# Making and taking row maxima of an attention's first group inside the last three projection rounds

## The edit

Units 0 to 5 are made and taken in the last three rounds, a pair in each: TensorE makes the pair after two of the four token tiles of the values' product, VectorE takes it between the keys' bias and the keys' low part. Units 6 and 7 stand where 0 and 1 stood, and the turn of the first group's maxima stands ahead of the last low queries. Units 8 to 13 stay behind the last queries' product. The turns of the next context and tokens, which write the same banks, wait for the reductions.

```diff
--- before.py
+++ after.py
@@ -386,6 +386,7 @@
 UNITS = 2 * TPB
 AHEAD = 2 * UNITS - 2
 COLS = HG * TPB
+ROUNDS_AHEAD = UNITS // 2 - 1
 BLOCK = 32
 
 
@@ -568,9 +569,9 @@
     return last
 
 
-def project_values(e, out, w, src):
+def project_values(e, out, w, src, which=range(TPB)):
     rows = as_tokens(out)
-    for t in range(TPB):
+    for t in which:
         for k in range(KD):
             for px, pw in PASSES:
                 last = e.matmul(rows[:, t, :], src[px][:, k, t * P:(t + 1) * P], w[pw][:, k, :],
@@ -615,6 +616,10 @@
         raw = {"k0": S.w["wk0"], "v0": S.w["wv0"], "q0": S.w["wq0"]}
         w = {j: [sb(f"w_{j}_{p}", [P, KD, D], F32R)[:, :, :] for p in ("hi", "lo")] for j in raw}
         whi, wlo = sem("whi"), sem("wlo")
+
+        def units_ahead(b):
+            first = 2 * (b - B + ROUNDS_AHEAD)
+            return range(first, first + 2)
 
         def k0_bank(b):
             return pJ[(3 * b) % 2]
@@ -661,6 +666,8 @@
             @block.tensor
             def _(e):
                 def turn_context(b):
+                    if b > B - ROUNDS_AHEAD:
+                        e.wait_ge(ahead.taken, 2 * (b - B + ROUNDS_AHEAD) - 1)
                     if b < 2:
                         e.wait_ge(S.ld_c[b], 16)
                     else:
@@ -673,6 +680,8 @@
                     nb.wait(e, b)
                     if b:
                         e.wait_ge(low_h, b)
+                    if b > B - ROUNDS_AHEAD:
+                        e.wait_ge(ahead.taken, 2 * (b - B + ROUNDS_AHEAD))
                     turn(e, S, pH, hn).then_inc(turned_h, 1)
 
                 turn_context(0)
@@ -686,18 +695,23 @@
                         turn_tokens(0)
                     if b:
                         e.wait_ge(q0.low, b * KD)
-                    project_values(e, v0_bank(b), w["v0"], cT).then_inc(v_done, 1)
+                    project_values(e, v0_bank(b), w["v0"], cT, range(KD))
+                    if b >= B - ROUNDS_AHEAD:
+                        e.wait_ge(low_h, b + 1)
+                        for m in units_ahead(b):
+                            ahead.make(e, m)
+                    project_values(e, v0_bank(b), w["v0"], cT, range(KD, TPB)).then_inc(v_done, 1)
                     if b + 1 < B:
                         turn_context(b + 1)
                     e.wait_ge(low_h, b + 1)
                     if b == B - 1:
-                        for m in range(2):
+                        for m in units_ahead(B):
                             ahead.make(e, m)
                     e.wait_ge(k0.taken, (b + 1) * KD)
                     project_heads(e, q0_bank(b), w["q0"], hT).then_inc(q0.done, 1)
                     if b + 1 < B:
                         turn_tokens(b + 1)
-                for m in range(2, AHEAD):
+                for m in range(UNITS, AHEAD):
                     ahead.make(e, m)
 
             @block.gpsimd
@@ -817,17 +831,19 @@
                                                in1=mb[:, :], op0=ALU.add, op1=ALU.mult).then_inc(k0.taken, 1)
                     if b + 2 < B:
                         stats(b + 2)
+                    if b >= B - ROUNDS_AHEAD:
+                        for m in units_ahead(b):
+                            ahead.take(e, m)
                     k0.cut_low(e, b)
                     if b + 1 < B:
                         mask(b + 1)
                         low_context(b + 1)
-                for m in range(2):
+                for m in units_ahead(B):
                     ahead.take(e, m)
+                ahead.turn(e)
                 low_queries(B - 1)
-                for m in range(2, AHEAD):
+                for m in range(UNITS, AHEAD):
                     ahead.take(e, m)
-                    if m == UNITS - 1:
-                        ahead.turn(e)
 
 
 def out_rows(S, b, g):
```

## The computation

```python
def _L0_xattn_ref(query, key, value, mask, wq, bq, wk, bk, wv, bv, wo, bo):
    q = _split_heads(query @ wq.T + bq, B, S)      # query: layernorm of x
    k = _split_heads(key @ wk.T + bk, B, S)        # key, value: the context
    v = _split_heads(value @ wv.T + bv, B, S)
    scores = jnp.einsum('bhqd,bhkd->bhqk', q, k) / math.sqrt(D_K)
    scores = jnp.where(m == 0, jnp.float32(-1000000000.0), scores)
    p_attn = jax.nn.softmax(scores, axis=-1)
    x = jnp.einsum('bhqk,bhkd->bhqd', p_attn, v)
    return x.transpose(0, 2, 1, 3).reshape(B, S, D) @ wo.T + bo
```

## The kernel as it stood

| what | value |
|---|---|
| median of 3 runs | 1699.51 us |
| lowest, highest | 1696.61, 1700.89 us |
| profiled execution | 1695.67 us |
| its span | 1693.7 us |
| TensorE matmuls busy | 1517.4 us (90%) |
| VectorE busy | 1290.3 us (76%) |
| ScalarE busy | 981.7 us (58%) |
| GpSimd busy | 633.5 us (37%) |
| mean granted TensorE clock | 0.932 of full speed |

### One profiled run, no edit

How to read it: one execution, slowest core, us unless ns; L and a number is a source line. 1 busy time by engine, 2 the same in 40 slices (tenths; PEclk the granted TensorE clock), 3 DMA queues, 4 the chain that set the end, 5 groups by cost and what they waited for, 6 DMA issues and landing times. The chain is left out here.

```text
span 1693.7 us, 28396 instructions
## 1 busy us (share of the span) xinstructions
PE 1517.4 (90%) x10910; PEld 978.5 (58%) x10910; DVE 1290.3 (76%) x2070; ACT 981.7 (58%) x1243; POOL 633.5 (37%) x957
## 2 busy tenths in 40 slices
PE   6979999999887379999999999778879999999855
PEld 5853333333376279999999999645533333333443
DVE  5879999999565946657665564378879999999687
ACT  4737888888723134444444444335538888888544
POOL 3314555555112125344342332243324444443020
PEclk8979999999987579999999999979979999999987
DMA  7964555555263022222222221067735555544102
GB/s 237 343 203 103 121 122 122 121 122 122 69 248 103 24 60 83 89 72 79 83 83 91 72 75 35 31 211 272 228 93 119 123 122 124 122 122 101 36 1 100
DMA packets 118326, 198.58 MB, mean 117 GB/s; under 512 B 29536, under 2 KB 63136, under 8 KB 117168
## 3 DMA queue, kind: packets, MB, share of 16 engines
q1 hardware_dynamic: 83824, 111.22, 21.0%
q0 software_dynamic: 33504, 84.47, 19.4%
q10 hardware_dynamic: 864, 1.08, 0.2%
HBM read 117.77 MB, written 77.87 MB: 116 GB/s over the span
## 5 line engine op out<-in xcount | busy, mean ns | idle before, releaser
L1078 ACT ACTIVATE i_room<-a_ring 128x1024 f32<-128x1024 f32 x512 | 522.7, 1027 | 140.4 <-PE a_ring L1023 140.2
L450 DVE TENSOR_REDUCE logit<-a_ring 128x2 f32<-128x1024 f32 x484 | 576.6, 1220 | 26.0 <-PE a_ring L444 25.9
L1035 PE MATMUL a_pout<-i_room,values 128*17 128x256 f32 x4096 | 321.5, 387 | 0.7 <-ACT i_room L1078 0.7
L1695 ACT ACTIVATE e_full<-e_pH,b1T 128x320 f32<-128x320 f32 x256 | 135.1, 528 | 247.3 <-PE e_pH L1647 236.6
L1662 PE MATMUL e_pY<-fc_w,e_hid_hi 128*128 128x512 f32 x640 | 237.1, 407 | 0.0
L1023 PE MATMUL a_ring<-i_qk 64*128 64x512 f32 x768 | 194.4, 503 | 2.1 <-DVE logit L450 1.5
L1663 PE MATMUL e_pY<-fc_w,e_hid_lo 128*128 128x256 f32 x640 | 179.8, 281 | 0.0
L444 PE MATMUL a_ring<-i_qk 64*128 64x512 f32 x712 | 164.8, 460 | 7.4 <-DVE a_pout L1128 6.7
L1023 PEld LDWEIGHTS a_ring<-i_qk 64*128 64x128 f32 x768 | 72.7, 186 | 169.0 <-DVE logit L450 103.0
L1756 POOL DMA_INDIRECT w<-normed,slot_get x80 | 83.6, 1044 | 226.8 <-PE fc_turned L1632 200.7
L1748 DVE TENSOR_TENSOR e_hid_lo<-e_full,e_hid_hi 128x640 fp32r<-128x640 f32 x128 | 118.1, 923 | 56.1 <-ACT e_hid_hi L1704 56.1
(11 more groups left out here) (326 smaller groups left out, 2532.0 us busy)
## 6 DMA issues: line engine op xcount, KB each, us to landing
ks<-i_room SPq DMA_DIRECT2D x64, 256.0 KB, 4.5
outs<-a_osb SPq DMA_DIRECT2D x64, 256.0 KB, 2.7
qs<-i_room SPq DMA_DIRECT2D x60, 256.0 KB, 4.2
fc_raw<-in_L_ffn_fc_w SPq DMA_DIRECT2D x15, 1024.0 KB, 5.5
i_qk<-ks POOLq DMA_DIRECT2D x84, 128.0 KB, 3.4
i_qk<-qs POOLq DMA_DIRECT2D x84, 128.0 KB, 3.6
BIG<-outs SPq DMA_DIRECT2D x64, 128.0 KB
ytok<-r_zeros SPq DMA_DIRECT2D x8, 1024.0 KB
```

The costliest lines, as they stand in the source:

```text
L450: return e.tensor_reduce(nmax[:, :].rearrange("p (x y t) -> p x y t", x=2, y=2)[:, :, p, t], bank[:, :, :], AX.X, ALU.max, negate=True)
L1035: mm = e.matmul(pout[n % 2][32 * h:32 * h + VW, at], v[:, b * TPB + t, g * HG + h, :], pexp[t][:, h, at], start=(t == 0 and half == 0), st ...
L1078: e.activation(pexp[t][:, 2 * p:2 * p + 2, :], score_bank(n * U + i)[:, :, :], ACT.Exp).then_inc(exped, 1)
L1695: e.activation(full[s % 2][:, h * WIDE:(h + 1) * WIDE], pH[h][:, 0:WIDE], ACT.Silu, bias=S.b1T[:, n * KF + f:n * KF + f + 1]).then_inc(act, 1)
```

## A guess before measuring

TensorE bounds the last projection rounds, then VectorE the tail. VectorE's tail ends 3.9 us earlier, the moves of the maxima leave 2 to 3 us, summed to about 3 us: 1696.5 us, range 1692.5 to 1700.5.

## Measured

Change in run time: -0.25%.

| | median | lowest to highest |
|---|---|---|
| before, timed beside it (11 runs) | 1698.46 us | 1694.38 to 1700.89 |
| after (11 runs) | 1693.94 us | 1691.28 to 1695.59 |

The ratio is 0.9975 with an interval of 0.9964 to 0.9985: by the ratio 4.2 us less, between 2.5 and 6.1 (the two medians differ by 4.5). The profiled execution of the changed kernel took 1695.37 us with a span of 1693.4 us.

The account below looks back on a forecast made before the run.

Parts of the forecast that it names:

- six reductions out of the tail: VectorE's tail behind the projections: six of twelve back-to-back reductions leave it, at 1.14 us each, 6.8 us.
- three pairs of products on TensorE: Last rounds of the projections: two units cost TensorE 0.66 us, and three added pairs cost 2.0 us.
- waits of the first and the last pair: TensorE in the rounds: 1.1 us at the next context's turn behind the first reduction, about 0.5 us for the last pair's bank.
- last queries' product later by: End of TensorE's projections: the added pairs and waits make the queries' product end some 3.6 us later.
- VectorE's tail ends earlier by: Tail before the attention: by VectorE's own sum it ends near 118.2 instead of 122.1 us, 3.9 us saved.
- what ends the stage: ScalarE's queue, through at about 117.2 us: moves of the maxima land at an estimated 119 to 120 and end the stage.
- attention starts earlier by: End of the projection stage: with the moves of the maxima as its end, 2 to 3 us saved.
- 0.55 for the turn: Turn of the maxima, 0.55 us: moves from VectorE's tail ahead of the low queries, where about 1 us was idle.
- the prediction's 0.66 us: TensorE in the rounds: the cost of two units, one pair, counted for three added pairs as 2.0 us.
- The wait behind the statistics: First of these rounds: statistics delay VectorE's first reduction to about 82.5 to 83.6 us; TensorE waits another 1.1 us.
- The fear that the loads had not landed or that VectorE's load would stall all rounds: Strongest way to slower: first group's loads missing at 80.5 us and stalls over 7 us; about 1703 us. Slower: 0.06.
- The clock: Rival in the experiment with unused tail products: kernel before wins 4 us, the change on top nothing; no chance given.

## Review

### Why the prediction was right: a shorter VectorE tail, less a price in the rounds

**The main cause.** The change takes six row-maximum reductions out of the tail of the projection stage, a stretch in which VectorE works without a gap and everything waits for it. Putting six back lengthened that stretch by 6.79 us on the changed kernel and by 6.80 us on the kernel before, which is 1.13 us each. Against that stand the rounds, bound by TensorE: the last queries' product ends 4.14 us later, measured from TensorE's turn of the context in the fifth round, which is ahead of the change, and with the moved units left out altogether the whole 4.14 us came back there. The early turn of the maxima takes the rest out of the tail, 0.6 us (3.29 + 4.14 - 6.79); no run moved it alone. The stretch from that point to the attention's start fell from 50.83 to 47.54 us, by 3.29 us, and the time by 4.2 us with an interval of 2.5 to 6.1. The prediction (1696.5 us, range 1692.5 to 1700.5, some 3 us saved, most likely within 0.3%) named this cause, and the measured 1693.94 us lies in its range. Of the 2.6 us between forecast and measurement, 1 us is the kernel before itself, which took 1698.46 us when timed beside the changed one and 1699.51 us when the forecast was made.

| step of the prediction | predicted | measured |
|---|---|---|
| six reductions out of the tail | 6.8 us | 6.8 us |
| three pairs of products on TensorE | 2.0 us | 2.8 us |
| waits of the first and the last pair | 1.1 + 0.5 us | 0.9 + 0.5 us |
| last queries' product later by | 3.6 us | 4.14 us |
| VectorE's tail ends earlier by | 3.9 us | 3.3 us |
| what ends the stage | the moves of the maxima | VectorE |
| attention starts earlier by | 2 to 3 us | 3.3 us |

The waits are what remains of each round's growth behind 0.94 us for its pair, so they hold TensorE's restart too. The prediction's own terms for VectorE's tail (6.8 for the reductions and 0.55 for the turn, less 3.6 for the rounds) add up to 3.75 us and not to its 3.9; in the trace the turn had cost the tail 0.65 us.

**The tail was sized right.** The pace from start to start (1.13 us) and not the length of one (1.21 us) is what counts, as neighbours overlap a little. The Trainium skill, in VectorE: DVE Perf Modes (the section on the errata and its fixed extra latency), gives 120 cycles plus the elements at 0.96 GHz for a PSUM source, from which one estimates 1.19 us for 1024 elements. The trace has 1.21 us for one and 1.13 us for the pace, and the pace decides.

**A pair of products cost more than the prediction's 0.66 us.** That figure is the distance from the start of a pair to the start of the queries' product behind it, and leaves out what the products on both sides lose. In the middle of the values' product, between its second and third token tile, a pair costs 0.94 us: the second of the three rounds, in which TensorE waits for nothing behind its turn of the context, went from 10.00 to 10.94 us. In the trace of the changed kernel, 0.20 us pass from the last product of values to the pair and 0.23 us from the first product behind it to the next, where values' products otherwise follow each other every 0.11 or 0.12 us; the weight load behind the pair waited 0.36 us for its issue. The first of these gaps could have been read before: the pair of the kernel before starts 0.21 us behind the last product of values (101.79 to 102.00 us). Three times 0.28 us make the rounds 0.8 us dearer than predicted; the two waits came out 0.3 us shorter, and so the price was under-estimated by 0.5 us.

**The wait behind the statistics came as foreseen, a little shorter.** VectorE finished the statistics of a later sequence before it took the first pair (reduction at 82.14 us), and the next turn of the context, which writes the same bank, stood idle for 0.74 us. The fear that the loads had not landed or that VectorE's load would stall all rounds didn't come true. VectorE was taken to be booked at over 10 us in each of these rounds; in the changed kernel it was busy for 10.2, 9.7 and 9.1 us in rounds of 11.8, 10.9 and 11.0 us. In the second round TensorE's turn of the context has no such stall, and in the third the last pair waited 0.2 us for its bank plus its restart.

**The step that failed: the moves don't end the stage.** The prediction took them to land two to three microseconds after their last issue at 117.2 us, and gave 1 us of the gain back for it. In the changed kernel that issue ended at 117.06 us, but the attention's first instruction came at 119.11 us, 0.66 us behind the end of VectorE's last reduction, the same distance as before the change (0.65 us). With the moved units left out VectorE was done so early that the moves did end the stage, 1.75 us from the last issue to the attention's first instruction. By that distance, read from one trace, they would have allowed an estimated 118.81 us in the changed kernel: they missed being the limit by 0.3 us. The two errors, 0.5 us too cheap in the rounds and 1 us too dear in the moves, went against each other, and that the sum of 3 us came out close to the 3.3 us of the trace is in part luck.

**The clock is not the cause.** TensorE's granted clock falls to the lower of its two levels (1.2 and 2.4 GHz) in the tail, before the change at about 109.6 us and after it at about 115.2 us. With unused products that kept it at 2.4 GHz through the tail, the stretch of the kernel before stayed at 50.84 us and its time at 1.0006 of the one without, and the change still shortened the stretch by 3.31 us. In a tail that VectorE bounds, a slow TensorE only shortens its own idle time. Of the 3.29 us, 2.37 were left in the profiled executions some 17 us into the attention, at the first product of the first group that is loaded there. Counted from TensorE's first product in the attention, the lower clock lasted 11.6 us in the changed kernel (from 120.73 us) and 9.1 us in the kernel before (from 124.35 us). But that time is not fixed by the kernel: the changed kernel with six reductions put back, profiled twice, had 9.6 and 8.5 us of it there and came to that product 0.47 us apart. So the clock may have taken a part of the gain back in these executions; that the change does this in general is not shown. The Trainium skill says in TensorE: Matmul & The Clock Gate (Part 1) that "the default state is throttled, and activity releases the throttle"; the trace agrees in the tail of the kernel before, with a clock of 0.50 while TensorE has nothing to do for 1.56 to 2.02 of 4.00 us, but in the attention the clock stayed at 0.50 for the 9.1 and 11.6 us named above, in which TensorE was mostly busy (3.80, then 4.00 of 4.00 us between 124 and 132 us in the changed kernel).

**Two profiled executions are not the timed difference.** Their spans, 1693.7 and 1693.4 us, differ by 0.3 us though the attention starts 3.3 us earlier. The difference is lost in a later stage that the change doesn't touch, whose first and last turns of tokens stand in the kernel before at

```profile
L1146 PE MATMUL c_pH<-ident,c_hn x64: 272/273/473, 1123.8 to 1229.0; 128*128 128x128 f32 x64
```

and in the changed kernel at

```profile
L1162 PE MATMUL c_pH<-ident,c_hn x64: 272/273/476, 1120.9 to 1229.3; 128*128 128x128 f32 x64
```

that is 105.2 and 108.4 us. The six other profiled executions of this study have 107.6 to 108.5 us, so it is the profiled execution of the kernel before that was quick there, and the change has no part in it.

**What stays open.** With six reductions put back, the changed kernel took 1.0047 and, timed again, 1.0032 of the time of the kernel before, while its stretch was 3.5 us (0.2%) longer; the lower ends of the intervals are 1.0033 and 1.0018. The traces show no place for a further loss. The kernel before with six more took 1.0051 with a stretch 6.8 us (0.4%) longer. With the moved units left out the stretch was 6.7 us (0.4%) shorter and the time 0.9972 of the one before, hardly less than the changed kernel's 0.9975. The stretch repeats to 0.01 us between profiled executions that should share it (50.83 and 50.84, 47.54 and 47.53, 54.33 twice), and the medians stand in its order, though neighbours overlap in their intervals; how exactly a microsecond of it becomes one of the time was not settled.

### What to carry to other kernels

Work of a second engine that stands in a row behind a product can be moved under the product, and what it wins is the tail's pace times the number moved, less what the first engine pays for each insertion. Take that price with the gaps on both sides of the insertion: here 0.94 us for a pair in the middle of the values' product and not the 0.66 us from its start to the next product's, plus the waits for a bank that both uses share. And before a chain is moved ahead, look for the next one that ends at the same place: here the moves of the maxima would have let the attention start only 0.3 us earlier, so the next microsecond off VectorE alone would have won, by this estimate, 0.3 us.

### What was not expected of the hardware

The lower clock outlasted the idle time by 9.1 us in the kernel before and 11.6 us in the changed one. In the changed kernel TensorE goes to work in the attention at 120.73 us, and by stretch (the granted clock is the third number from the end) it ran

```profile
124.00:128.00 4.00, 3.80 (x20) 1.32 (x18) 3.74 (x6) 2.76 (x3) 0.00 (x0) 0.50 0.68 123
128.00:132.00 4.00, 4.00 (x24) 1.20 (x24) 2.18 (x3) 2.05 (x2) 0.00 (x0) 0.50 0.01 2
132.00:136.00 4.00, 4.00 (x40) 1.50 (x36) 3.37 (x4) 2.69 (x3) 1.36 (x3) 0.96 0.00 0
```

at half the clock until about 132 us, although it was busy for 3.80 of 4.00 us and then without a gap. In the kernel before, TensorE works in the attention from 124.35 us on, and the clock was at half until about 133.5 us:

```profile
128.00:132.00 4.00, 3.81 (x18) 1.44 (x18) 3.67 (x4) 2.37 (x3) 0.00 (x0) 0.50 0.60 110
132.00:136.00 4.00, 4.00 (x36) 1.09 (x32) 2.70 (x3) 2.69 (x3) 0.00 (x0) 0.81 0.01 1
```

Products that kept the tail at full clock moved the fall into the attention's opening (about 125.1 to 131.9 us in the kernel before). In that one profiled execution the kernel before came 0.6 us sooner to the point some 17 us into the attention; two executions of one kernel differ there by 0.47 us, and the times (1.0006) show no gain.
